# Two slices of the experts' work moved between the units of self-attention's second half

### What is the reference?

```python
nx = _layernorm(x, ln1_w, ln1_b)
attn_out = _causal_attention(nx, Wqkv, bqkv, Wo, bo)
x = x + attn_out
nx2 = _layernorm(x, ln2_w, ln2_b)
for e in range(N_EXPERTS):
    h = jax.nn.gelu(jnp.einsum('bsd,fd->bsf', nx, fc1_w[e]) + fc1_b[e], approximate=False)
    y = jnp.einsum('bsf,df->bsd', h, fc2_w[e]) + fc2_b[e]
    moe_out = moe_out + y * dense_gates[..., e:e + 1]
...
return x + moe_out
```

### What does the change do?

The first 16 of the 64 steps (experts 0 to 3, first half's rows) are taken out of the loop behind the units. They become two slices of 8 steps, one between units 4 and 5, one between units 5 and 6. A slice uses the score banks for its up-projections, one bank for its gate (copied to SBUF by ScalarE), and the units' accumulator bank for its sum, which VectorE then keeps in SBUF. Maxima of later units can be placed between its steps. The first half's post stages are scheduled closer together, since the first slice needs all of them. The loop behind the units runs steps 16 to 63; the second half's post stages stand at steps 16 to 28 of it, and the first half's result is transposed and added at steps 35 to 38. The constants of the time model in `order2` are changed too, so the order of all items is computed anew.

```diff
+SLICES = 2
+PER_SLICE = 2 * FC
+SLICED = SLICES * PER_SLICE
+POST_AT = tuple(SLICED + k for k in (0, 1, 2, 6, 7, 9, 11, 12))
+EARLY_OUT = (E * FC + 3, E * FC + 5, E * FC + 6)
...
-    pe = lambda columns, passes=1: passes * columns / 1.8
+    pe = lambda columns, passes=1: passes * columns / 2.4
...
+    main = []
+    for u in range(UNITS):
+        for kt in range(kts2(u // NG) + 1):
+            main += [("score", u, (kt, t)) for t in range(PAIRS) if kt < kts2(u // NG)]
+            main += [("values", u, kt - 1)] if kt else []
+        if NG <= u < NG + SLICES:
+            main += [("moe", u - NG, l) for l in range(-1, PER_SLICE + 1)]
...
+    post = [(2000, 1400), (5000, 2900), (8000, 5400), (15000, 1400), (18000, 1700), (22000, 3600), (27500, 800),
+            (29500, 600)]
...
-    post = [(10000, 1500), (14000, 2000), (20000, 3500), (26000, 1500), (30000, 3000), (36000, 4500),
-            (42000, 800), (46000, 800)]
...
+            if w == "moe" and post_stage == len(post):
+                starts.append((max([now, scores[2], dve if (u, x) == (0, -1) else 0.0] + [gelu[u, x] + 700 if 0 <= x < PER_SLICE else 0.0]),
+                               2, main[0]))
...
+            def gelu(m, bank):
+
+                k = m // FC % E * FC + m % FC
+                act.wait_ge(S["h_psum"], m + 1)
+                if m >= 4:
+                    act.wait_ge(S["h_gated"], m - 3)
+                act.activation(PRf[:, (m % 4) * QH:(m % 4 + 1) * QH], ps[:, bank, :], ACT.Gelu,
+                               bias=b1c[:, k:k + 1]).then_inc(S["h_gelu"], 1)
...
+                if what == "moe":
+                    m, e = PER_SLICE * u + x, 2 * u + (x > 0)
+                    if x < 0:
+                        act.wait_ge(S["av_done"], ABASE2[NG + u + 1])
+                    if x in (-1, 1):
+                        act.wait_ge(S["g_psum"], e + 1)
+                        if e >= 2:
+                            act.wait_ge(S["h_gated"], FC * (e - 1))
+                        act.activation(gates[:, e % 2, :], ps[:, 6, :], ACT.Copy).then_inc(S["g_copied"], 1)
+                    for k in ((m + 1, m + 2) if x < 0 else (m + 2,) if x + 2 < PER_SLICE else ()):
+                        gelu(k, 4 + k % 2)
+                    continue
...
+            def gated(m, gate):
+
+                dve.wait_ge(S["h_gelu"], m + 1)
+                if m >= 4:
+                    dve.wait_ge(S["h_used"], m - 3)
+                dve.tensor_tensor(PRf[:, (4 + m % 4) * QH:(5 + m % 4) * QH],
+                                  PRf[:, (m % 4) * QH:(m % 4 + 1) * QH], gate, ALU.mult).then_inc(S["h_gated"], 1)
...
+                if what == "moe" and 0 <= t < PER_SLICE:
+                    e = 2 * u + t // FC
+                    dve.wait_ge(S["g_copied"], e + 1)
+                    gated(PER_SLICE * u + t, gates[:, e % 2, :])
+                if what == "moe" and t == PER_SLICE:
+                    dve.wait_ge(S["h_used"], PER_SLICE * (u + 1))
+                    if u:
+                        dve.wait_ge(S["y_part"], u)
+                        dve.tensor_tensor(YT, YT, ps[:, ACC, :], ALU.add).then_inc(S["y_part"], 1)
+                    else:
+                        dve.tensor_copy(YT, ps[:, ACC, :]).then_inc(S["y_part"], 1)
...
+            for m in range(SLICED, NHALF * E * FC):
                 if m in POST_AT:
                     post(POST_AT.index(m), 1)
-                e, c = (m // FC) % E, m % FC
-                act.wait_ge(S["h_psum"], m + 1)
-                if m >= 4:
-                    act.wait_ge(S["h_gated"], m - 3)
-                act.activation(PRf[:, (m % 4) * QH:(m % 4 + 1) * QH], ps[:, m % 4, :], ACT.Gelu,
-                               bias=b1c[:, e * FC + c:e * FC + c + 1]).then_inc(S["h_gelu"], 1)
-            for half in range(NHALF):
-                act.wait_ge(S["h_used"], (half + 1) * E * FC)
-                act.activation(XT[:, half * QH:(half + 1) * QH], ps[:, 6 + half, :], ACT.Copy)\
-                   .then_inc(S["yt_copied"], 1)
+                gelu(m, m % 4)
+            act.wait_ge(S["h_used"], NHALF * E * FC)
+            act.activation(XT[:, QH:], ps[:, 7, :], ACT.Copy).then_inc(S["yt_copied"], 1)
...
+            def half_out(half, bank):
+
                 dve.wait_ge(S["yo_psum"], half + 1)
                 xs = X[:, half * QB:(half + 1) * QB, :].rearrange("p b d -> p (b d)")
                 os = NX[:, half * QB:(half + 1) * QB, :].rearrange("p b d -> p (b d)")
-                dve.tensor_tensor(os, xs, ps[:, half, :], ALU.add).then_inc(S["out_ready"], 1)
+                dve.tensor_tensor(os, xs, ps[:, bank, :], ALU.add).then_inc(S["out_ready"], 1)
+
+            for m in range(SLICED, NHALF * E * FC):
+                if m in POST_AT:
+                    next(post1)
+                if m == EARLY_OUT[0]:
+                    dve.wait_ge(S["h_used"], E * FC)
+                    dve.wait_ge(S["y_part"], SLICES)
+                    dve.tensor_tensor(XT[:, 0:QH], ps[:, 6, :], YT, ALU.add).then_inc(S["yt0_ready"], 1)
+                if m == EARLY_OUT[2]:
+                    half_out(0, 6)
+                dve.wait_ge(S["g_psum"], m // FC + 1)
+                gated(m, ps[:, 4 + (m // FC) % 2, :])
+            half_out(1, 1)
...
+            def up(m, bank, back):
+
+                half, e, c = m // (E * FC), (m // FC) % E, m % FC
+                if m >= back:
+                    pe.wait_ge(S["h_gelu"], m - back + 1)
+                pe.matmul(ps[:, bank, :], fc1[:, e, c * P:(c + 1) * P], XT[:, half * QH:(half + 1) * QH],
+                          start=True, stop=True).then_inc(S["h_psum"], 1)
+
+            def gate(k, bank):
+
+                half, e = divmod(k, E)
+                if e == 0:
+                    pe.wait_ge(*PORTS[half][-1][3:])
+                pe.matmul(ps[:, bank, :], sel[:, e, :], gT3[:, half * QH:(half + 1) * QH],
+                          start=True, stop=True).then_inc(S["g_psum"], 1)
+
+            def down(m, bank, first, last):
+
+                half, e, c = m // (E * FC), (m // FC) % E, m % FC
+                if e == 0 and c == 0:
+                    pe.matmul(ps[:, bank, :], fc2b[:, :], gT[:, half * QH:(half + 1) * QH],
+                              start=True, stop=False, skip_group_check=True)
+                pe.wait_ge(S["h_gated"], m + 1)
+                pe.matmul(ps[:, bank, :], fc2[:, e, c, :], PRf[:, (4 + m % 4) * QH:(5 + m % 4) * QH],
+                          start=first and m % (E * FC) != 0, stop=last, skip_group_check=True).then_inc(S["h_used"], 1)
+
             pe.wait_ge(S["m0_free"], len(M0))
             for what, u, x in ITEMS2:
+                if what == "moe":
+                    m = PER_SLICE * u + x
+                    if x < 0:
+                        pe.wait_ge(S["moe_in"], 48)
+                        pe.wait_ge(S["exp_done"], SBASE2[NG + u + 1])
+                        gate(2 * u, 6)
+                        for k in (m + 1, m + 2):
+                            up(k, 4 + k % 2, 2)
+                    elif x < PER_SLICE:
+                        if x == 1:
+                            pe.wait_ge(S["g_copied"], 2 * u + 1)
+                            gate(2 * u + 1, 6)
+                        if x + 2 < PER_SLICE:
+                            up(m + 2, 4 + m % 2, 2)
+                        if x == 0:
+                            pe.wait_ge(S["acc_copied"], UNITS + NG + u + 1)
+                        down(m, ACC, x == 0, x == PER_SLICE - 1)
+                    continue
...
+                        if NG < u <= NG + SLICES:
+                            pe.wait_ge(S["y_part"], u - NG)
...
+            gate(SLICED // FC, 4 + SLICED // FC % 2)
+            for m in (SLICED, SLICED + 1):
+                up(m, m % 4, 4)
             MM = NHALF * E * FC
+            for m in range(SLICED, MM):
                 if m in POST_AT and POST_AT.index(m) in POST_PORTS:
                     post(POST_PORTS.index(POST_AT.index(m)), 1)
+                if m == EARLY_OUT[1]:
+                    pe.wait_ge(S["yt0_ready"], 1)
+                    for t in range(QB):
+                        i = pe.transpose(ps[:, 6, t * P:(t + 1) * P], XT[:, t * P:(t + 1) * P], ident[:, :])
+                    i.then_inc(S["yo_psum"], 1)
+                k = m // FC + 1
+                if m % FC == 1 and k < NHALF * E:
+                    if k >= SLICED // FC + 2:
+                        pe.wait_ge(S["h_gated"], FC * (k - 1))
+                    gate(k, 4 + k % 2)
                 if m + 2 < MM:
+                    up(m + 2, (m + 2) % 4, 4)
+                down(m, 6 + m // (E * FC), m == SLICED, m % (E * FC) == E * FC - 1)
+            pe.wait_ge(S["yt_copied"], 1)
+            for b in range(QB):
+                t = QB + b
+                i = pe.transpose(ps[:, 1, b * P:(b + 1) * P], XT[:, t * P:(t + 1) * P], ident[:, :])
+            i.then_inc(S["yo_psum"], 1)
```

(95 more changed lines are left out.)

### What did one profiled run look like?

The page is one execution under the profiler, slowest core; times in us unless marked ns, Lnnn a source line. Parts: engine busy times, 40 slices in busy tenths (PEclk is TensorE's granted clock), DMA queues, the critical chain, the costliest instruction groups (busy, mean ns, idle before and its releaser), DMA issues.

```text
span 1549.1 us, 26923 instructions
## 1 busy us (share of the span) xinstructions
PE 1428.7 (92%) x11216; PEld 578.3 (37%) x11216; DVE 1240.2 (80%) x1463; ACT 1037.6 (67%) x1842; POOL 115.4 (7%) x144
## 2 busy tenths in 40 slices
PE   4688899999999999999999999999989878888999
PEld 2344333333333333333333333333333434433333
DVE  4899999999999999999999999995444657723433
ACT  1110588888888888888888888887868434553333
POOL 8000500000000000000000003000100210000000
PEclk8665699999999999999999999999999667877999
DMA  8251500000040000012000000000300150000000
GB/s 286 85 176 59 111 1 1 8 1 1 1 93 1 1 8 1 1 36 58 2 1 8 1 1 3 1 1 1 94 16 1 55 163 1 1 1 0 1 1 14
DMA packets 24861, 50.42 MB, mean 33 GB/s; under 512 B 3972, under 2 KB 8716, under 8 KB 24100
## 3 DMA queue, kind: packets, MB, share of 16 engines
q1 hardware_dynamic: 24036, 47.40, 10.6%
q10 hardware_dynamic: 704, 1.31, 0.3%
HBM read 28.77 MB, written 19.93 MB: 31 GB/s over the span
## 4 chain that ended last, share of the span: by engine, by line
DVE 53%; PE 40%; DMA 3%; ACT 2%; issue 2%; SPq 0%; POOL 0%; ACTq 0%; POOLq 0%; DVEq 0%
DVE PM L1006 48%; PE ps L1231 9%; PE ps L1196 6%; PE ps L1588 4%; PE ps L1557 4%; PE ps L1185 3%; PE ps L1546 3%; PE ps L1533 3%; PE ps L1209 2%; PE ps L1505 1%; ACT PR L704 1%; DVE PM L1130 1%; PE ps L1252 1%; PE ps L1317 1%; DMA K<-k2parts 1%
## 5 line engine op out<-in xcount | busy, mean ns | idle before, releaser
L1006 DVE TENSOR_REDUCE PM<-ps 128x2 f32<-128x1024 f32 (+1 forms) x832 | 971.1, 1183 | 35.2 <-PE ps L1185 29.7
L704 ACT ACTIVATE PR<-ps 128x512 f32<-128x512 f32 (+3 forms) x1592 | 841.2, 583 | 202.2 <-PE ps L1196 94.7
L1185 PE MATMUL ps<-KS,QU 64*128 64x512 f32 (+1 forms) x1664 | 573.4, 467 | 37.2 <-DVE PM L1006 26.6
L1196 PE MATMUL ps<-QU,KS 64*128 64x512 f32 x1400 | 512.8, 446 | 0.0
L1231 PE MATMUL ps<-PR,Vf 128*32 128x256 f32 (+1 forms) x6000 | 504.2, 407 | 0.6 <-ACT PR L761 0.6
L1196 PEld LDWEIGHTS ps<-QU,KS 64*128 64x128 f32 x1400 | 211.5, 186 | 288.9 <-ACT PR L704 272.4
L1185 PEld LDWEIGHTS ps<-KS,QU 64*128 64x128 f32 x1664 | 233.8, 195 | 80.8 <-DVE PM L1006 48.5
L1231 PEld LDWEIGHTS ps<-PR,Vf 128*32 128x32 f32 x6000 | 120.0, 108 | 258.0 <-issue 139.3
L761 ACT ACTIVATE PR<-ps 128x1024 f32<-128x1024 f32 x100 | 96.4, 1023 | 23.1 <-PE ps L1209 21.4
L822 ACT ACTIVATE PR<-ps,b1c 128x512 f32<-128x512 f32 x64 | 43.9, 687 | 90.5 <-PE ps L1557 89.4
L1130 DVE TENSOR_REDUCE PM<-ps 128x2 f32<-128x1024 f32 (+3 forms) x64 | 63.6, 1022 | 28.0 <-PE ps L1505 14.9
(11 more groups left out here) (166 smaller groups left out, 709.5 us busy)
## 6 DMA issues: line engine op xcount, KB each, us to landing
kparts<-K SPq DMA_DIRECT2D x24, 512.0 KB, 4.3
KS<-kparts SPq DMA_DIRECT2D x6, 1601.0 KB, 14.5
ctxT<-in_ctxT SPq DMA_DIRECT2D x12, 256.0 KB, 5.5
KS<-kparts SPq DMA_DIRECT2D x24, 128.0 KB, 4.1
q2parts<-flat SPq DMA_DIRECT2D x4, 512.0 KB, 3.3
k2parts<-flat SPq DMA_DIRECT2D x4, 512.0 KB, 5.3
Q<-q2parts SPq DMA_DIRECT2D x4, 512.0 KB, 8.2
K<-k2parts SPq DMA_DIRECT2D x4, 512.0 KB, 8.8
```

The costliest lines, as they stand in the source:

```text
L704: act.activation(dst, src, ACT.Exp).then_inc(S["exp_done"], 1)
L1006: dve.tensor_reduce(PM[:, 2 * t:2 * t + 2, qb, i], ps[:, bank:bank + 2, 0:cwidth(i)], AX.X, ALU.max)\
L1185: return pe.matmul(ps[:, use_bank(n) + r, 0:cwidth(i)], QU[row, u % 3, t, qb * P:(qb + 1) * P], keys[g % 2][row, t, i * CW:i * CW + cwidth ...
L1196: pe.matmul(ps[:, score_bank(n), :], keys[(u // NHALF) % 2][row, t, kt * P:(kt + 1) * P], QU[row, u % 3, t, :], start=True, stop=True, til ...
```

### How fast was the old version?

| | |
|---|---|
| time, median of 3 runs | 1542.15 us (1538.07 to 1551.11) |
| the profiled execution's own time | 1550.82 us |
| its span | 1549.1 us |
| PE (TensorE matmul) busy | 1428.7 us, 92% |
| DVE (VectorE) busy | 1240.2 us, 80% |
| ACT (ScalarE) busy | 1037.6 us, 67% |
| mean granted TensorE clock | 0.911 of full speed |

### Did it help?

The kernel now needs 2.8% more time.

The changed kernel took 1586.74 us (median of 4 runs, 1584.46 to 1591.5) beside 1546.63 us for the kernel before (median of 4 runs, 1538.07 to 1554.98). The medians differ by 40.1 us. The ratio over all the runs is 1.0276, 95% interval 1.0239 to 1.0314, which is about 42 us: the changed kernel is slower.

A forecast was written before the change was run, and what follows sets the result against it. TensorE was taken to bound the tail, but not alone the units, where scores wait for ScalarE's exponentials. Tail -27.6 us plus units' stretch +19.6 us gave -8 us: 1534 us, range 1518 to 1551.

The forecast's parts named there:

- The step that failed: Between the units: maxima placed inside the slices free the units, so some 10 us of TensorE's idle time is filled.
- The tail: Behind the units: taking 16 expert steps out removes 28.6 us; the tail becomes some 27.6 us shorter.
- the post stages among fewer steps: In the tail: the same post stages spread among fewer expert steps should cost about 2 us more.
- the earlier output of the first half: In the tail: putting out the first half's result earlier gives back about 1 us.
- The edges: At the slices' edges: draining scores and exponentials and two ScalarE table changes per slice cost about 5 us in all.
- the net: Units' stretch: 28.6 us of moved steps, less 10 filled and 4 from the clock, plus 5 of edges: 19.6 us longer.
- filling and the clock: Units' stretch: some 10 us of idle time filled, perhaps 4 us from dense expert matmuls raising the clock.
- The last unit: Last unit: gains nothing, as its maxima are already done and its clock of 0.50 has no expert work beside it.
- The named way to the other side: Units 5 and 6 at half clock, nothing filled, edges 10 us: +11 us, 1553 us; slower by over 1% had chance 0.16.

### Why was the prediction wrong?

The prediction was 1534 us, 8 us faster; the kernel became slower by 40.1 us in the medians and about 42 us by the ratio (1586.74 beside 1546.63 us, ratio 1.0276, interval 1.0239 to 1.0314).

**Main cause: the maxima that run between the steps of the first slice.** (The maxima are reductions on VectorE over extra matmuls, side work that a later unit of four heads needs; a slice is 8 expert steps put between two units.) With the maxima kept out of the slices alone, the kernel took 1562.17 us beside 1540.51 us, ratio 1.0107 (1.0055 to 1.016): 1.7 of the 2.8 per cent are theirs, about 26 us by the ratios and 18 us by the medians. The first slice fell from 43.7 to 19.5 us, and units 5 and 6, which got the maxima back, took 53.6 us in place of 57.9 us.

**The step that failed** was that maxima placed inside the slices free the units, so that some 10 us of TensorE's idle time would be filled. They freed almost nothing and they were not filler: units 5 and 6 took 58.5 us before and 57.9 us after, with TensorE idle for 8.7 and 9.1 us of them. The kernel before already spoke against it: of the 12.9 us for which the scores' matmuls stood idle there, 12.7 us ended with an exponential of ScalarE, and moving VectorE's maxima left that wait as it was, 13.2 of 13.2 us after the change. What the maxima did instead:

- In the slice they closed a loop through two engines. VectorE's program placed the next gating (the multiplication by the gate) behind two reductions, whose matmuls stood behind the previous down-projection on TensorE. A step took 4.1 to 4.4 us, with TensorE idle ahead of the down-projection for 1.2 to 1.45 us of it. With only VectorE's gating moved one step ahead, a step took 2.64 us and the slice 30.8 us instead of 43.7 us. The total of that run, 1582.67 us, ratio 1.0252 (1.0186 to 1.0317), does not show this gain clearly, so the loop's 12.9 us are read from the slice alone; that profiled run was 13 us longer at a lower granted clock ahead of the slice, in instructions that had not changed. The Trainium skill, "PSUM — Partial Sum Buffer", section "Engine vs sequencer instructions", says that VectorE's queue is a strict FIFO and that matmuls run in program order. The trace agrees: in the first slice the gating ran straight behind the second of two reductions in six of the eight steps and behind a single one in the others, while the reductions stood idle for 14.8 us behind TensorE.
- The other 11.3 us (30.8 against 19.5 us) are the maxima's own work and the row terms made from them, which the units did not give back. Unit 6, left without maxima, took 29.5 us at a granted clock of 0.56; with 10 reductions put back beside it, it took 25.1 us at 0.86. The missing maxima are not all that sets this: with the slices put whole into the old order unit 6 kept its maxima and still took 31.4 us, at 0.75.

**A cost that the prediction did not have: the new order itself.** The prediction priced the moved steps, and took the order of everything else to be as good as before. The new order without any slices took 1556.6 us beside 1540.51 us, ratio 1.0108 (1.0057 to 1.0159). Unit 4 ended with maxima of unit 5 still to be made, and the stretch to the end of unit 5's values took 46.2 us for 31.2 us. With the post stages (the first half's way from attention to the experts) back at their old times the gap moved to the next unit and the ratio stayed at 1.0089 (1.0055 to 1.0122), so the tight post stages alone are not what makes it. Which constant of the time model does was not tried, so the cause inside the new order stays open. Beside the slices the order's cost is seen as a gap of 11.25 us ahead of the first slice; in totals it is less clear there: slices without maxima gave 1.0055 in the old order, 1.0107 in the new one, and 1.01 in the new one with the slices a unit later and the old post times, with intervals that overlap.

**The tail was right.** 27.6 us were forecast; 145.8 fell to 118.6 us, 27.2 us. Two small terms of that sum were off and cancelled: the post stages among fewer steps were allowed 2 us and cost about 1 us (the piece ahead of the second half's steps fell by 27.65 us, from 83.70 to 56.05, where 28.6 us of steps had left it), and the 1 us for the earlier output of the first half does not show, as the last window took 4.80 us before and after.

**The edges were about right, the net was not.** The two slices were sized at 28.6 us of steps and 5 us of edges, 33.6 us together. Put whole into the old order, without maxima, they took 17.8 + 17.3 = 35.1 us, and unit 6 grew by 4.1 us. But the 14 us that filling and the clock were to give back did not come: the granted clock went from 0.83 to 0.80 in unit 5 and from 0.88 to 0.56 in unit 6. So the slices as such are a small loss: 1554.23 us beside 1546.48 us, ratio 1.0055 (1.0029 to 1.0081).

**The last unit was right:** 29.8 us before and after, at a clock of 0.50.

**The named way to the other side** (units without maxima as sparse as the last one, at half clock) happened in unit 6: 29.5 us, clock 0.56. As a price it was too low: it gave 1553 us, since it counted the maxima in the slice as merely useless, not as 24.2 us (43.7 - 19.5) of longer slice, and had no term for the order. The stated range ended at 1551 us, short even of that price.

### What carries over to other kernels?

Before work is put beside other work to fill idle time, write down each engine's program in that stretch and look for a loop: an instruction queued behind one whose input comes from the far side of the same step. Count as saved only what the stretch that loses the work demonstrably gives up; here a unit without its side work ran at a lower granted clock and took 29.5 us in place of 27.3 us. And when a change moves constants of a planner as well as work, price the new order by itself, by asking for each unit whether its inputs are still ready when the unit before it ends.

### What did the runs show of the hardware that was not expected?

The same instructions ran at very different granted clocks in three profiled runs: units 3 and 4, unchanged between the changed kernel, the one without maxima in the slices and the one with gating a step ahead, took 49.35 us at 0.83 and 0.81, 56.45 us at 0.50 and 0.69, and 62.35 us at 0.50 and 0.54. What selects the level there was not found; a difference of some 12 us between the spans of two profiles of this kernel therefore proves nothing unless the stretch itself is compared.

TensorE was busy for 27.17 of 29.80 us in the last unit of the changed kernel and still had a granted clock of 0.50, the 1.2 GHz level; the second half's expert steps, which begin 56 us later, were granted 1.00, the 2.4 GHz level, with 57.75 of 57.75 us busy. The Trainium skill, "TensorE: Matmul & The Clock Gate", section "What's actually happening", says that the throttled state is the default and that activity releases it. Read as busy time, this trace does not bear that out: a unit of score and value matmuls that was busy for most of its 29.80 us stayed at the lower level throughout, and what would have released it was not tried.

The switch between exponentials and Gelu cost ScalarE its table load and hardly more: each load took 1.28 us, four of them 5.2 us for both slices, and in slice 1 the Gelu began 0.06 us behind its load (1387.60 + 1.28 us, then 1388.94 us).
